# The last two tiles' rows added by one-hot products instead of through the table

**Profiler page.** The page is one execution under the profiler, slowest core; times in us unless marked ns, Lnnn a source line. Parts: engine busy times, 40 slices in busy tenths (PEclk is TensorE's granted clock), DMA queues, the critical chain, the costliest instruction groups (busy, mean ns, idle before and its releaser), DMA issues.

```text
span 303.4 us, 5240 instructions
## 1 busy us (share of the span) xinstructions
PE 256.1 (84%) x1577; PEld 235.1 (77%) x1578; DVE 196.5 (65%) x412; ACT 158.1 (52%) x285; POOL 121.6 (40%) x145
## 2 busy tenths in 40 slices
PE   0756576999999998999999999999999999998400
PEld 0646464889798887999999999999999999988400
DVE  2968889786359313876666677766666677763134
ACT  3336978987664336555554445555454445551011
POOL 4478557649652113233234444333334444110211
PEclk9978697799999999999999999999999999998955
DMA  6952523468989353444444333444444343400074
GB/s 170 299 151 66 137 68 93 120 220 249 304 266 316 142 199 117 162 146 150 138 158 149 104 110 139 156 138 147 147 156 144 96 125 136 138 17 2 35 247 168
DMA packets 31342, 45.69 MB, mean 151 GB/s; under 512 B 14104, under 2 KB 25760, under 8 KB 31328
## 3 DMA queue, kind: packets, MB, share of 16 engines
q0 software_dynamic: 4416, 21.50, 21.4%
q1 hardware_dynamic: 20752, 14.03, 16.7%
q10 hardware_dynamic: 6160, 9.98, 9.3%
HBM read 33.57 MB, written 11.93 MB: 150 GB/s over the span
## 4 chain that ended last, share of the span: by engine, by line
PE 66%; DVE 15%; DMA 8%; ACT 4%; issue 3%; POOL 2%; SPq 1%; ACTq 0%; DVEq 0%
PE pY L55 9%; PE pY L59 8%; PE pY L57 8%; PE pT L1544 5%; PE pG L55 4%; PE pG L57 3%; PE pG L59 3%; PE pU L57 3%; PE pU L59 3%; PE pU L55 3%; DMA x_resid<-in_x_dram 2%; PE bank L55 2%; PE bank L59 2%; PE bank L57 2%; DMA yr<-results 2%
## 5 line engine op out<-in xcount | busy, mean ns | idle before, releaser
L507 POOL DMA_INDIRECT results<-yb,dest x19 | 18.7, 986 | 93.2 <-DVE yb L1180 93.2
L55 PE MATMUL pY<-Wd_hi,hT_hi 128*128 128x384 f32 x126 | 45.1, 358 | 0.2 <-issue 0.2
L59 PE MATMUL pY<-Wd_hi,hT_lo 128*128 128x384 f32 x126 | 42.4, 336 | 0.0
L57 PE MATMUL pY<-Wd_lo,hT_hi 128*128 128x384 f32 x126 | 42.3, 336 | 0.0
L742 ACT CAST xaT_hi<-pX 128x256 fp32r<-128x256 f32 x19 | 7.1, 373 | 46.5 <-PE pX L1519 46.5
L501 POOL DMA_INDIRECT bin<-base_products,tok x18 | 22.0, 1221 | 17.1 <-issue 7.9
L493 POOL DMA_INDIRECT xin<-normed,tok x19 | 18.6, 979 | 23.2 <-PE pX L1505 9.7
L766 ACT CAST hT_hi<-pT 128x896 fp32r<-128x896 f32 x19 | 17.2, 907 | 18.5 <-PE pT L1544 18.5
L55 PE MATMUL bank<-Wbase_hi,x2T_hi 128*128 128x448 f32 x64 | 24.6, 384 | 0.7 <-ACT brow L635 0.7
L55 PEld LDWEIGHTS pY<-Wd_hi,hT_hi 128*128 128x128 f32 x126 | 23.7, 188 | 1.7 <-issue 0.8
L57 PEld LDWEIGHTS pY<-Wd_lo,hT_hi 128*128 128x128 f32 x126 | 23.8, 189 | 0.0
(11 more groups left out here) (256 smaller groups left out, 735.7 us busy)
## 6 DMA issues: line engine op xcount, KB each, us to landing
base_products<-brow ACTq DMA_DIRECT2D x16, 448.0 KB, 3.4
yr<-results SPq DMA_DIRECT2D x8, 256.0 KB, 5.1
raw<-in_L_ffn_gate_B_dram SPq DMA_DIRECT2D x8, 224.0 KB, 2.6
raw<-in_L_ffn_up_B_dram SPq DMA_DIRECT2D x8, 224.0 KB, 3.2
raw<-in_L_ffn_down_A_dram SPq DMA_DIRECT2D x7, 256.0 KB, 4.8
x_resid<-in_x_dram SPq DMA_DIRECT2D x4, 256.0 KB, 5.4
q<-in_fside_BxS2xS_dram ACTq DMA_DIRECT2D x4, 256.0 KB, 7.0
normed<-q ACTq DMA_DIRECT2D x4, 256.0 KB, 3.9
```

The source lines that it names most:

```text
L55: m.matmul(outs[i], hi, whi[i], start=first, stop=False, skip_group_check=True)
L57: m.matmul(outs[i], hi, wlo[i], start=False, stop=False, skip_group_check=True)
L59: ins = m.matmul(outs[i], lo, whi[i], start=False, stop=last, skip_group_check=True)
L507: g.indirect_dma_start(out=yg, out_offset=bass.IndirectOffsetOnAxis(ap=dest[:, j:j + 1], axis=0), in_=yb[:, :], in_offset=None).then_inc(d ...
```

**Timings so far.**

| | before |
|---|---|
| median of 3 runs | 305.18 us (304.8 to 308.1) |
| profiled execution | span 303.4 us; no time of its own beside it is recorded, the runs lie 1.4 us or more above it |
| PE busy | 256.1 us (84%) |
| DVE busy | 196.5 us (65%) |
| ACT busy | 158.1 us (52%) |
| POOL busy | 121.6 us (40%) |

**Reference program.**

```python
conf = jax.nn.sigmoid(jnp.einsum('bsh,eh->bse', x, conf_W) + conf_b)
top_bids, sel = jax.lax.top_k(conf * expert_wealth, K)          # K = 2
routing = jax.nn.softmax(top_bids, axis=-1)
...
for e in range(E):
    g = base_g + x @ gate_A[e] @ gate_B[e] * SCALING
    u = base_u + x @ up_A[e] @ up_B[e] * SCALING
    h = jax.nn.silu(g) * u
    oe = h @ base_down + h @ down_A[e] @ down_B[e] * SCALING
    we = jnp.sum(routing * (sel == e), axis=-1)
    out = out + we[..., None] * oe
...
x = x + jnp.tanh(g_ffn[0]) * ffn(layernorm(x))
```

**Modification.** The rows of tiles 17 and 18 (`LATE = 2`) are no longer scattered. A weight for each of their rows is computed beside the sorting plan (`latew`, with 16 small products). Their places in the table get rows of zeros, and GpSimd builds two one-hot matrices of 128 rows by 1024 tokens. The results of the two tiles are weighted as they leave PSUM, split into `y_hi` and `y_lo`, and multiplied by the one-hot matrices into four PSUM banks, which VectorE adds to the tokens. The reload waits for 17 scatters, the zeros and the last up product (`s_u`), since `yr` now lies where the B weights lay. The order at the end changes on every engine.

```diff
-            sp.wait_ge(d_y, 16 * PT)
+            sp.wait_ge(s_u, PT)
+            sp.wait_ge(d_nil, 16 * LATE)
+            sp.wait_ge(d_y, 16 * (PT - LATE))
...
+            def late_rows():
+
+                pool.wait_ge(s_wlo2, NCH - CH_1)
+                g.memset(nil[:, :], 0.0).then_inc(s_prep, 1)
+                g.iota(icount[:, :], pattern=[[1, NT * P]], base=0, channel_multiplier=0).then_inc(s_prep, 1)
+                g.tensor_copy(latet[:, :], tok[:, PT - LATE:PT]).then_inc(s_prep, 1)
+                pool.wait_ge(s_prep, 1)
+                for i in range(LATE):
+                    g.indirect_dma_start(out=yg, out_offset=bass.IndirectOffsetOnAxis(ap=dest[:, PT - LATE + i:PT - LATE + i + 1], axis=0),
+                                         in_=nil[:, :], in_offset=None).then_inc(d_nil, 16)
+
+            def late_onehot(i):
+
+                pool.wait_ge(s_prep, 3)
+                g.tensor_scalar(onehot[:, i, :], icount[:, :], latet[:, i:i + 1], None, ALU.is_equal).then_inc(s_onehot, 1)
+
-            for j in range(1, PT + 3):
+            for j in range(1, PT + 3 - LATE):
...
+                if j == 6:
+                    late_rows()
+                if 8 <= j < 8 + LATE:
+                    late_onehot(j - 8)
-            for b in range(0, NB, 2):
+            for b in range(NB):
                 pool.wait_ge(s_out1, TB * (b + 1))
-                pool.wait_ge(s_second, b // 2 + 1)
+                pool.wait_ge(s_second, b + 1)
                 bt = slice(TB * b, TB * (b + 1))
-                g.tensor_tensor(xs_all[:, bt, :], xs_all[:, bt, :], yr[:, 1, bt, :], ALU.add).then_inc(s_sum[b], 1)
+                g.tensor_tensor(xs_all[:, bt, :], xs_all[:, bt, :], yr[:, 1, bt, :], ALU.add).then_inc(s_both, 1)
...
+            def late_hi(j, source):
+
+                i = j - (PT - LATE)
+                act.wait_ge(s_y, j + 1)
+                act.wait_ge(s_latew, 1)
+                a.activation(y_hi[:, i, :], source, ACT.Copy, scale=latew[:, i:i + 1]).then_inc(s_yhi, 1)
...
+            h_hi(PT - 1)
+            z_hi(PT - 2)
+            second_rows(0)
+            second_rows(1)
+            late_hi(PT - 2, pY[:, 0:H])
+            z_hi(PT - 1)
+            second_rows(2)
+            second_rows(3)
+            late_hi(PT - 1, pG[:, 0, 0:H])
...
+            h_lo(PT - 1)
+            z_lo(PT - 2)
+            z_mask(PT - 1, source=pU[:, 0, 0:GR])
+            first_rows(0)
+            first_rows(1)
+            late_lo_rows(PT - 2, pY[:, 0:H])
+            z_lo(PT - 1)
+            first_rows(2)
+            first_rows(3)
+            late_lo_rows(PT - 1, pG[:, 0, 0:H])
+            for b in range(NB):
+                bt = slice(TB * b, TB * (b + 1))
+                dve.wait_ge(s_both, b + 1)
+                dve.wait_ge(s_whole, b + 1)
+                v.tensor_tensor(xs_all[:, bt, :], late_bank(b)[:, :].rearrange("p (t h) -> p t h", t=TB), xs_all[:, bt, :],
+                                ALU.add).then_inc(s_sum[b], 1)
...
             pe.wait_ge(s_plan, 1)
+            pe.wait_ge(s_lateb, 1)
+            for g in range(NG):
+                ins = m.matmul(A[6][:, 256:256 + 3 * LATE], atrow[:, g, :], lateb[:, g].rearrange("p a i -> p (a i)"),
+                               start=(g == 0), stop=(g == NG - 1))
+            ins.then_inc(s_latep, 1)
...
-            last_down()
+            last_down(range(0, 4))
             z_T(PT - 1)
+            last_down(range(4, IC))
             down_B_products(PT - 1, group(PT - 1), pG[:, 0, 0:H])
+            pe.wait_ge(s_onehot, LATE)
+            for i in range(LATE):
+                pe.wait_ge(s_ylo, i + 1)
+                for b in range(NB):
+                    for y in (y_hi, y_lo):
+                        for t in range(TB):
+                            q = (TB * b + t) * P
+                            ins = m.matmul(late_bank(b)[:, t * H:(t + 1) * H], onehot[:, i, q:q + P], y[:, i, :],
+                                           start=(i == 0 and t == 0 and y is y_hi), stop=(i == LATE - 1), skip_group_check=True)
+                    if i == LATE - 1:
+                        ins.then_inc(s_whole, 1)
```

More of the change, by code:

```diff
@@ L84, in build @@
     assert PT % 2 == 1
+    LATE = 2
     assert TB == 2 and HC == 2 and I2 == P and ER == 512 and IH <= 512 and fside.shape[1] == S
@@ L101, in build @@
         identb = sb("identb", [P, P], BF16)
-        WB_hi = sb("WB_hi", [P, 2, G, I], F32R)
-        WB_lo = sb("WB_lo", [P, 2, G, I], F32R)
         WA_hi = sb("WA_hi", [P, HC, 2, G, GR], F32R)
@@ L119, in build @@
         gates = sb("gates", [P, 2])
+        latew = sb("latew", [P, LATE])
+        wb_scope = ExitStack()
+        WB_hi = sb("WB_hi", [P, 2, G, I], F32R, wb_scope)
+        WB_lo = sb("WB_lo", [P, 2, G, I], F32R, wb_scope)
         base_scope = ExitStack()
@@ L212, in build @@
                 atrow = sb("atrow", [P, NG, P], BF16, quant)
+                lates = sb("lates", [P, NG, LATE], F32, quant)
+                lateb = sb("lateb", [P, NG, 3, LATE], BF16, quant)
         part2 = ExitStack()
@@ L235, in build @@
             yb = s2("yb", [P, H])
+            nil = raw[:, 0, 0:H]
+            icount = raw[:, 2:4, :].rearrange("p a w -> p (a w)")[:, 0:NT * P].bitcast(I32)
+            latet = s2("latet", [P, LATE])
+            onehot = s2("onehot", [P, LATE, NT * P], F32R)
         base_scope.close()
@@ L240, in build @@
             bin_ = sb("bin", [P, 2, 2, I], F32, bin_scope)
+        wb_scope.close()
         part3 = ExitStack()
@@ L244, in build @@
             yr = sb("yr", [P, K, NT, H], F32, part3)
+            y_hi = sb("y_hi", [P, LATE, H], F32R, part3)
+            y_lo = sb("y_lo", [P, LATE, H], F32R, part3)
         psum = ExitStack()
@@ L300, in build @@
         d_rows = [[sem(f"d_rows{b}_{k}") for k in range(K)] for b in range(NB)]
-        s_out1, s_second, d_out = sem("s_out1"), sem("s_second"), sem("d_out")
+        s_out1, s_second, s_both, d_out = sem("s_out1"), sem("s_second"), sem("s_both"), sem("d_out")
+        s_lateb, s_latep, s_latew = sem("s_lateb"), sem("s_latep"), sem("s_latew")
+        s_prep, d_nil, s_onehot = sem("s_prep"), sem("d_nil"), sem("s_onehot")
+        s_yhi, s_ylo, s_whole = sem("s_yhi"), sem("s_ylo"), sem("s_whole")
         s_sum = [sem(f"s_sum{b}") for b in range(NB)]
@@ L356, in results, with late_bank @@
             return yg[g0:g0 + TB * P, :].rearrange("(t p) h -> p t h", p=P)
+        def late_bank(b):
+            return (pG[:, 1, :], pU[:, 1, :], pT[:, 0, :], pT[:, 1, :])[b]
         def unit_of(u):
@@ L806, in _, with second_rows @@
             tile(PT - 1, last=True)
[L807 to L810, removed]
+            def late_hi(j, source):
[3 more added lines that the diff above has]
+                a.activation(y_hi[:, i, :], source, ACT.Copy, scale=latew[:, i:i + 1]).then_inc(s_yhi, 1)
+            def second_rows(b):
                 act.wait_ge(d_rows[b][1], 16)
@@ L1106, in _ @@
             v.tensor_scalar(share[:, :, :], share[:, :, :], gates[:, 1:2], None, ALU.mult).then_inc(s_share, 1)
+            dve.wait_ge(s_share, 3)
+            link(v.tensor_tensor(lates[:, :, :], attile[:, :, PT - LATE:PT],
+                                 share[:, :, :].rearrange("p k t -> p (k t)").unsqueeze(2).to_broadcast([P, NG, LATE]), ALU.mult))
+            for i in range(3):
+                ins = v.tensor_copy(lateb[:, :, i, :], lates[:, :, :])
+                if i < 2:
+                    link(ins)
+                    link(v.tensor_tensor(lates[:, :, :], lates[:, :, :], lateb[:, :, i, :], ALU.subtract))
+                else:
+                    ins.then_inc(s_lateb, 1)
+            dve.wait_ge(s_latep, 1)
+            v.tensor_reduce(latew[:, :], A[6][:, 256:256 + 3 * LATE].rearrange("p (a i) -> p i a", a=3), AX_X, ALU.add).then_inc(s_latew, 1)
             dve.wait_ge(s_plan, 1)
@@ L1225, in _, with late_lo_rows, first_rows @@
             tile(PT - 1, (PT - 1) % 2, last=True)
[L1226 to L1233, removed]
+            def late_lo_rows(j, source):
+                i = j - (PT - LATE)
+                dve.wait_ge(s_yhi, i + 1)
+                v.scalar_tensor_tensor(out=y_lo[:, i, :], in0=source, scalar=latew[:, i:i + 1], in1=y_hi[:, i, :],
+                                       op0=ALU.mult, op1=ALU.subtract).then_inc(s_ylo, 1)
+            def first_rows(b):
                 dve.wait_ge(d_rows[b][0], 16)
@@ L1579, in last_down_A, with last_down @@
                 ins.then_inc(s_down, 1)
-            def last_down():
+            def last_down(chunks_):
                 pe.wait_ge(s_gadd, PT - 1)
-                for c in range(IC):
+                for c in chunks_:
                     split_product([pG[:, 0, 0:H]], hT_hi[:, c, :], hT_lo[:, c, :],
```

**Estimate beforehand.** Bound: a serial tail through memory, not a busy engine. Last sum near 289.6 plus 3.8 us storing: span near 293.4; about 1 us added ahead: 294.4; plus 1.8 us to median: 296.2. Predicted 296.0 us, 293.2 to 299.2.

**Outcome.** New time over old: 0.9688, so faster.

| | before | after |
|---|---|---|
| median | 306.18 us (304.8 to 308.1, 4 runs) | 294.63 us (293.96 to 295.15, 4 runs) |
| ratio to before, 95% interval | | 0.9688 [0.9641, 0.9736] |
| profiled execution | span 303.4 us | span 292.1 us, own time 293.96 us |
| POOL busy | 121.6 us | 132.1 us |
| issue of the 17th tile's store | 270.41 us | 269.81 us |

The kernel became about 3% faster. Run twice more beside the experiments, the changed kernel came to 0.9704 and 0.9721 of the kernel before. Some executions of the kernel before are disturbed (over 1.5% longer than its fastest); the ratios leave them out, so they need not equal the quotient of the medians.

What follows compares the result with a forecast made beforehand.

Steps and rivals of the forecast that it cites:

- The main cause: End of kernel: a serial tail of store, reload and last sums; the change takes the last two tiles out of it.
- The reload starts near 273 and has landed by about 282: Tail: reload waits for the 17th tile's store (270.41), starts near 273 instead of 288.2; landed by about 282 if equally long.
- 32 products at 0.12 us, the last sum 19.2 us after the 17th tile's store: End: 32 one-hot products keep TensorE busy from 284.1 to 288.0; final adds, each at most 0.86 us, end near 289.6.
- Moving the z transpose hides 1 us: Last tile: moving its z transpose forward hides the round trip, so its product ends at 284.1 instead of 285.06.
- y_hi and y_lo follow the last product within 1 us: Behind the last product: y_hi and y_lo, each like the 0.43 us copy, are done by about 285.1.
- Storing takes 3.8 us after the last sum: Kernel's end: old last sum at 299.58 in a span of 303.4, so storing takes 3.8 us: new span near 293.4.
- About 1 us is added ahead: Before the tail: 16 small products before the first transpose (under 0.72 us) and GpSimd's extra work around tile 7, together about 1 us.
- The danger: reloaded rows ahead of the last z correction hold TensorE up: VectorE's order at the end: a reload landing only near 290 would hold TensorE's last product; time about 306 us.

**Why the prediction was right.**

The forecast was 296.0 us; the medians were 294.6, 296.4 and 296.0 us in three sets of runs. The main cause is the one that was named: the last tile's rows no longer go through memory, so the table's reload starts behind the store of the 17th tile, the last that is still stored, at 272.35 instead of 288.24 us, and its landing and the weighting lie beside the last tile's products. From that store to the end the kernel before took 33.0 us, the changed one 22.3. Part of the 33.0 is a fall of TensorE's clock; an execution of the kernel before without it, with only a memory order changed, took 30.8, so the shorter end is worth 8.5 us without that fall and 10.7 with it. Less the 1 us or so that the change adds ahead, this agrees with the ratios (0.9688 to 0.9721, 8.5 to 9.5 us). Holding the reload back by 6.5 us more, with everything else left as changed, cost 6.2 us again, part of that through the lower clock after TensorE's pause.

Point by point:

- *The reload starts near 273 and has landed by about 282.* It started at 272.35; the last rows landed at about 282.5, where ScalarE had waited 0.98 us for them. There is slack for a later start: two profiled executions, one of them of the changed kernel itself, issued it 4.3 and 4.5 us behind the store instead of 2.5 and ended 22.2 and 22.4 us behind the store, as the others did.
- *32 products at 0.12 us, the last sum 19.2 us after the 17th tile's store (289.6 less 270.41).* The products took 0.12 us each, and the last sum ended at 289.03, 19.2 us after. The total was met, but by errors that cancelled: counted from that store, the last tile's own product ended at 12.8 us instead of 13.7, `y_lo` at 15.8 instead of 14.7, the one-hot products at 17.9 instead of 17.6 and the last sum 1.3 us behind them instead of 1.6. That the sum came out to 0.1 us is luck.
- *Moving the z transpose hides 1 us.* This step failed; by its own rows the round trip was 0.76 us (283.67 to 284.43), and nothing of it was gained. With the transpose put back behind the whole down product the kernel took the same time (22.2 us from that store to the end). The forecast counted on VectorE being free; it was weighting reloaded rows. What brought the product forward is the clock: in the profiled execution of the kernel before TensorE had been granted 0.72 from 276 to 282 us, in the changed kernel 1.00 (its upper level, 2.4 GHz). The windows of the two kernels (us, then busy time and count of PE, PEld, DVE, ACT, POOL, then granted clock, DMA share, GB/s):

```profile
276.00:282.00 6.00, 5.75 (x34) 5.68 (x35) 2.00 (x4) 0.17 (x2) 0.86 (x1) 0.72 0.01 3
```

```profile
276.00:282.00 6.00, 5.51 (x45) 5.27 (x44) 4.21 (x10) 3.25 (x8) 1.96 (x2) 1.00 0.73 233
```

  The kernel before with nothing but a memory order changed was granted 1.00 there too, and its last product ended 12.9 us after the 17th tile's store. The fall came behind a wait of 1.08 us for `hT_hi`, but that wait stands in the changed kernel and in the other profile too. Such a fall stands in two of three profiles of the kernel before and its variants and in one of eleven of the changed kernel and its variants; whether the change makes it rarer is not shown.
- *y_hi and y_lo follow the last product within 1 us.* They did not: `y_lo` started 1.4 us after `y_hi` was ready, and TensorE stood 1.05 us for it. VectorE needed 6.0 us for eight weightings that take 0.48 us each alone: three of GpSimd's four adds met one and stretched it to 1.51, 1.11 and 1.50 us. With GpSimd's adds cut to one column, four took 1.66 us instead of 2.70, but `y_lo` came only 0.3 us earlier, since ScalarE then waited 2.06 us for the last reloaded rows.
- *Storing takes 3.8 us after the last sum.* This term was read wrongly. In the kernel before the last store had landed 2.2 us after the last sum (299.58 to 301.8); the end came with GpSimd's closing drain at 303.2. In the changed kernel it was 3.1 us to the end, and the store was the last.
- *About 1 us is added ahead.* Right: from the copied sorting plan to the 17th tile's store three profiles of the changed kernel took 171.8 to 172.0 us, three of the kernel before and its variants 170.5 to 171.1. Of it 0.37 us lies before the first transpose (8.83 us from the copied plan instead of 8.46), and one turn of 9.23 us became 8.57 when GpSimd's stores of zero rows went elsewhere. The first profile hid it behind a start that was 2.1 us earlier, probably by chance.
- *The danger: reloaded rows ahead of the last z correction hold TensorE up.* TensorE waited 0.64 us for that correction, as the rows land in time, but the danger is real: with the reload held back it waited 5.9 us, and the kernel took 300.4 us.

What bounds the end now is VectorE's line, with GpSimd's adds beside it, and close behind it the landing of the last reloaded rows. Letting ScalarE put the weighted second rows into the PSUM banks, taking the last tile's steps ahead of the fourth sequence's rows and spreading GpSimd's stores gave 291.75 us, about 1.3% less than the changed kernel beside it.

**What to carry to other kernels.**

When the last tiles of a loop go through memory and back, keep so many of them on the chip that the reload of all others lands before the last product ends. Two did it here, and a reload issued 2 us later cost nothing, so a third should gain nothing; no run varied the number. Then look again at the engine that takes the reloaded data: in these traces VectorE and ScalarE took their work in the order in which it was written, so work that unblocks another engine belongs ahead of work that only has to be done by the end. The new order alone brought the last sum 1.1 us forward in the profile (18.1 us behind the 17th tile's store instead of 19.2), but only 0.3 us at the end of the span. And do not read the stretch from the last sum to the span's end as the store without looking at which queue closes last.

**What the runs showed of the hardware.**

- GpSimd's closing drain ended about 4.7 us after its last work, in the kernel before (298.51 to 303.2), in the changed kernel (286.61 to 291.3) and with one memset added at the end (291.25 to 295.9), and the kernel did not end before it.
- VectorE's weighting with two inputs in SBUF (480 ns) took up to 1514 ns beside a GpSimd add, while a sum with one input in PSUM took 0.68 us beside such an add, the same as alone, and `y_lo`, which also reads PSUM, 0.47 us. In the variant with another order at the end the sum and an add are seen to overlap:

```profile
285.99 1.28 POOL L573 TENSOR_TENSOR x_resid<-x_resid,yr 128x512 f32<-128x512 f32 x1 [0.76 <-DVE x_resid L1305]
...
286.44 0.68 DVE L1322 TENSOR_TENSOR x_resid<-pU,x_resid 128x512 f32<-128x512 f32 x1
```

  The Trainium skill (SBUF — State Buffer, Who interferes with whom) says that a VectorE instruction with two SBUF inputs contends with a GpSimd instruction that reads SBUF, and one with a single SBUF input does not; the trace agrees on both.
- GpSimd's small work is dear: a copy of 128x2 from int32 took 1.08 us, the one-hot compare of 128x1024 2.87 us.
